# Sparse graph attention: odd pieces of 128 keys as half items in a run of their own

**Profile.** How to read it: one execution, slowest core, us unless ns; L and a number is a source line. 1 busy time by engine, 2 the same in 40 slices (tenths; PEclk the granted TensorE clock), 3 DMA queues, 4 the chain that set the end, 5 groups by cost and what they waited for, 6 DMA issues and landing times. The chain is left out here.

```text
span 2021.4 us, 53813 instructions
## 1 busy us (share of the span) xinstructions
PE 1896.2 (94%) x17562; PEld 1578.1 (78%) x17562; DVE 1298.4 (64%) x3153; ACT 958.7 (47%) x2209; POOL 472.1 (23%) x587
## 2 busy tenths in 40 slices
PE   5999994589999999999999689999999999999997
PEld 4777773367777777777778578888888888888886
DVE  6998856367777777777777745555555555555453
ACT  3222223368787877777777633233333222233221
POOL 0244340344444544444444300000000000000000
PEclk9999997699999999999999789999999999999999
DMA  9999936798887798877776201001000000000000
GB/s 369 393 399 389 360 134 236 256 317 274 281 269 238 250 292 259 265 238 242 222 229 206 67 22 32 32 32 31 31 31 31 26 29 29 31 28 24 31 11 21
DMA packets 177746, 336.57 MB, mean 167 GB/s; under 512 B 52755, under 2 KB 115235, under 8 KB 168992
## 3 DMA queue, kind: packets, MB, share of 16 engines
q0 software_dynamic: 50464, 146.28, 22.9%
q1 hardware_dynamic: 103952, 148.45, 21.1%
q10 hardware_dynamic: 23280, 41.21, 5.8%
HBM read 327.67 MB, written 60.10 MB: 192 GB/s over the span
## 5 line engine op out<-in xcount | busy, mean ns | idle before, releaser
L789 POOL DMA_INDIRECT kv<-kv_tab,att_rec x334 | 338.5, 1013 | 334.4 <-PE att_o_ps L884 145.2
L1204 PE MATMUL ff_hid_ps<-ff_hT,ff_high 128*128 128x256 f32 x2048 | 370.7, 282 | 1.7 <-DVE ff_hT L1354 1.7
L1280 ACT ACTIVATE it_tile<-ff_hid_ps,ff_b 128x256 f32<-128x256 f32 x256 | 107.5, 471 | 476.2 <-PE ff_hid_ps L1204 476.2
L1204 PEld LDWEIGHTS ff_hid_ps<-ff_hT,ff_high 128*128 128x128 f32 x2048 | 320.6, 189 | 9.5 <-DVE ff_hT L1354 2.1
L1220 PE MATMUL ff_w_ps<-ff_high,ff_hid 128*128 128x512 f32 x1024 | 323.1, 396 | 0.0
L912 ACT ACTIVATE att_kT<-att_tr_ps 128x512 f32<-128x512 f32 x330 | 200.5, 607 | 190.8 <-PE att_tr_ps L837 190.8
L1204 PE MATMUL ff_hid_ps<-ff_hT,rest_w1T 128*128 128x256 f32 x1024 | 288.2, 281 | 0.0
L1402 DVE TENSOR_TENSOR ff_hid<-it_tile,ff_hid 128x512 fp32r<-128x512 f32 x128 | 88.5, 692 | 286.2 <-ACT ff_hid L1283 280.9
L837 PE MATMUL att_tr_ps<-att_ident,kv 128*128 128x128 f32 x1320 | 217.6, 288 | 52.0 <-DMA kv<-kv_tab,att_rec 48.2
L925 ACT ACTIVATE att_s<-att_s_ps,att_negm 128x256 f32<-128x256 f32 x652 | 259.5, 509 | 0.0
L989 DVE TENSOR_REDUCE att_gmax<-att_s_ps 128x4 f32<-128x1024 f32 x164 | 200.6, 1223 | 70.6 <-ACT att_s L925 44.5
(11 more groups left out here) (204 smaller groups left out, 2586.3 us busy)
## 6 DMA issues: line engine op xcount, KB each, us to landing
qkv_adj<-in_adj_tab SPq DMA_DIRECT2D x64, 1024.0 KB, 9.6
att_qT<-q_tab SPq DMA_DIRECT2D x165, 128.0 KB
ctx_items<-att_orun SPq DMA_DIRECT2D x162, 130.0 KB
kv_tab<-qkv_kv ACTq DMA_DIRECT2D x7, 2056.0 KB, 23.7
qkv_x<-in_xT ACTq DMA_DIRECT2D x8, 1024.0 KB, 12.9
q_tab<-qkv_q ACTq DMA_DIRECT2D x8, 1024.0 KB, 26.3
it_reset<-in_x SPq DMA_DIRECT2D x16, 512.0 KB, 3.4
ff_cx<-ctx_items SPq DMA_DIRECT2D x62, 130.0 KB, 2.7
```

The source lines that it names most:

```text
L789: return pool.indirect_dma_start(out=out, out_offset=None, in_=src, in_offset=bass.IndirectOffsetOnAxis(ap=index.bitcast(U32), axis=0), ** ...
L1204: mm = pe.matmul(hid_ps[:, n % 2, j * RF:(j + 1) * RF], part(1, k)[:, i, f * P:(f + 1) * P], hT[l][:, i, :], start=(i, l, k) == todo[0], s ...
L1280: ins = act.activation(raw[n % 2][:, cols], hid_ps[:, n % 2, cols], ACT.Relu, bias=b1[:, f:f + 1])
```

**Timings so far.**

- time, median of 3 runs: 2024.57 us (2023.87 to 2027.74)
- the profiled execution: 2023.06 us, span 2021.4 us
- PE (TensorE matmul) busy: 1896.2 us, 94% of the span
- DVE (VectorE) busy: 1298.4 us, 64%
- ACT (ScalarE) busy: 958.7 us, 47%
- POOL (GpSimd) busy: 472.1 us, 23%

**Computes.**

```python
adj = bernoulli(clip(0.00195312 * w[:, None] * w[None, :], 0, 1))   # w[i] ~ (1+i)**-0.5, mean 1
mask = adj + eye(4096)                                # x: 4096 x 512, float32
q, k, v = heads(x @ Wq.T + bq), heads(x @ Wk.T + bk), heads(x @ Wv.T + bv)    # 8 heads of 64
scores = einsum('nhd,mhd->hnm', q, k) / sqrt(64)
attn = softmax(where(mask == 0, -1e9, scores), axis=-1)
ctx = einsum('hnm,mhd->nhd', attn, v).reshape(4096, 512)
h1 = layer_norm(x + ctx @ Wo.T + bo, ln1_g, ln1_b)
out = layer_norm(h1 + relu(h1 @ W1.T + b1) @ W2.T + b2, ln2_g, ln2_b)         # W1: 2048 x 512
```

**Patch.**

`CK`, the pieces of an item, becomes a parameter of `attend`, and it is called twice. The list is now cut into pieces of 128 keys. Where a tile has an odd number of pieces, its odd piece becomes a half item (`CK` = 1) in the first run; an empty half item stands ahead of all. The second run takes the other pieces as items of two. A half item is complete by itself: it has no running maximum and no fading of the result before; its maxima are stored beside its result. The feed-forward stage loads two results for each tile and joins them with weights exp(maximum - greater maximum) (`maxima`, `shares`, `divide`). A tile without an odd piece takes the empty half item, and one without full items an empty place. The core of the diff:

```diff
+            link(dve.tensor_scalar(gi[:, :], gi[:, :], 1, None, op0=ALU.arith_shift_right))
...
+            link(dve.scalar_tensor_tensor(odd[:, :], full[:, :], -2.0, gf[:, :], op0=ALU.mult, op1=ALU.add))
+            link(dve.scalar_tensor_tensor(cum_odd[:, :], cum_full[:, :], -2.0, cum[:, :], op0=ALU.mult, op1=ALU.add))
...
+            link(dve.tensor_scalar(past[0:T, 1:1 + IMAX], iota_item[0:T, :], end[:, 0:1], None, op0=ALU.is_ge))
+            link(dve.tensor_scalar(half_past[0], iota_item[0:T, 0:HMAX], end[:, 1:2], None, op0=ALU.is_ge))
+            link(dve.tensor_scalar(half_past[1], iota_item[0:T, 0:HMAX], end[:, 4:5], None, op0=ALU.is_ge))
+            link(dve.tensor_scalar(odd_of[0:T, :], ones[0:T, :], end[:, 2:3], None, op0=ALU.mult))
+            link(dve.tensor_scalar(size_of[:, :], ones[0:T, :], end[:, 3:4], None, op0=ALU.mult))
...
+            link(dve.tensor_scalar(rnd[:, 0:HMAX // NB], iota_item[:, 0:HMAX:NB], cum_odd[:, T - 1:T], None, op0=ALU.is_le))
+            link(dve.tensor_reduce(need[:, 1:2], rnd[:, 0:HMAX // NB], AX.X, ALU.add))
+            link(dve.tensor_scalar(need[:, 0:2], need[:, 0:2], 2.0, None, op0=ALU.max))
...
-                dve.wait_ge(tile_sum, 2 * len(TILES))
...
+def attend(nc, CK, kv, spread, q_tab, kv_tab, rec_tab, it_tile, it_rec, it_reset, count_of, most, ctx_out, ident_in, which_in):
...
+    KEYS = CK * P
+    alone = CK == 1
+    TU = HP * CK // 4
+    PAIRS = HP // TU
...
+                row = sp.value_load(it_rec[0:1, bass.ds(it.i, 1)], min_val=0, max_val=(2 * IMAX + T) * P)
+                sp.dma_start(rec[it.b][:, :], rec_tab[bass.ds(row, KEYS), :].rearrange("(p c) r -> p (c r)", c=CK)).then_inc(rec_in[it.b], 16)
...
-                sp.dma_start(ctx_out[bass.ds(it.i * P, P), :], orun[it.b % R3][:, :, :].rearrange("p h d -> p (h d)"))\
-                    .then_inc(ctx_stored[it.b % R3], 16)
+                first = it.b // SET * SET
+                at = it.k * NB + first
+                sp.dma_start(ctx_out[bass.ds(at * P, SET * P), :].rearrange("(i p) f -> p i f", p=P),
+                             left[:, first % slots:first % slots + SET, :]).then_inc(ctx_stored[first % slots // SET], 16)
...
+                    at, c = (u * PAIRS + n // CK) * P, n % CK
                     mm = pe.transpose(tr_ps[:, n * P:(n + 1) * P], kv[it.b][:, c, at:at + P], ident[:, :])
...
-            def probT(it, j):
...
-                for n in range(HB * CK):
-                    m, c = j * HB + n // CK, n % CK
-                    mm = pe.transpose(pT_ps[:, j, n * P:(n + 1) * P], s[it.b % R2][:, m, c * P:(c + 1) * P], ident[:, :])
+                    pe.wait_ge(pT_read, (it.i - 1) * TU + n + 1)
+                for at in range(PAIRS * CK):
+                    m, c = n * PAIRS + at // CK, at % CK
+                    mm = pe.transpose(pT_ps[:, n, at * P:(at + 1) * P], s[it.b % R2][:, m, c * P:(c + 1) * P], ident[:, :])
...
-                probT(it, 0)
-                probT(it, 1)
-                keysT(it.ahead(3), 1)
+                for n in range(TU):
+                    probT(it, n)
+                if TU > 1:
+                    keysT(it.ahead(3), 1)
                 scores(it.ahead(2))
                 values(it)
...
                 act.wait_ge(stat_done, it.i + 1)
-                if it.reused(NB):
-                    act.wait_ge(o_done, it.i - NB + 1)
-                act.activation(alpha[it.b][:, :], mdiff[it.b][:, :], ACT.Exp, scale=SCALE).then_inc(alpha_done, 1)
+                if not alone:
+                    if it.reused(NB):
+                        act.wait_ge(o_done, it.i - NB + 1)
+                    act.activation(alpha[it.b][:, :], mdiff[it.b][:, :], ACT.Exp, scale=SCALE).then_inc(alpha_done, 1)
...
-                dve.tensor_reduce(gmax[it.b][:, :], s_ps[:, it.b % R2, :, :].rearrange("p j (u k) -> p (j u) k", k=KEYS), AX.X, ALU.max)\
+                dve.tensor_reduce(gmax[it.b][:, :].rearrange("p (j u) -> p j u", u=HB), s_ps[:, it.b % R2, :, 0:HB * KEYS].rearrange("p j (u k) -> p j u k", k=KEYS), AX.X, ALU.max)\
                    .then_inc(max_done, 1)
                 dve.wait_ge(max_done, it.i + 1)
+                if alone:
+                    dve.tensor_scalar(negm[it.b][:, :], gmax[it.b][:, :], -SCALE, None, op0=ALU.mult).then_inc(stat_done, 1)
+                    return
+                reset = it_reset[:, bass.ds(it.i, 1)]
...
             def merge(it):
                 dve.wait_ge(pv_done, (it.i + 1) * U)
-                new = orun[it.b % R3][:, :, :].rearrange("p m v -> p (m v)")
-                dve.tensor_tensor(new, new, o_ps[:, 0:HP * (DK + 1)], ALU.add).then_inc(o_done, 1)
+                if alone:
+                    if it.reused(slots):
+                        dve.wait_ge(ctx_stored[it.b // SET], it.k * 16)
+                    dve.tensor_copy(most_of(it), gmax[it.b][:, :])
+                    dve.tensor_copy(orun(it), o_ps[:, 0:LEFT]).then_inc(o_done, 1)
+                else:
+                    dve.tensor_copy(most_of(it), mrun[it.b][:, :])
+                    dve.tensor_tensor(orun(it), orun(it), o_ps[:, 0:LEFT], ALU.add).then_inc(o_done, 1)
...
                 at = it.i * PER + AHEAD
-                fade(it, at)
+                if not alone:
+                    fade(it, at)
...
-                    wait_alone(sp, passed, (cn_done, g))
+                    wait_alone(sp, passed, (cn_done, g), (wo_done, g * TF))
...
-                        row = sp.value_load(it_last[0:1, bass.ds(g * (2 * TF) + (2 * t + n), 1)], min_val=0, max_val=(IMAX - 1) * P)
-                        sp.dma_start(cx[n * QT:(n + 1) * QT, t, :, :, :].rearrange("q j c v -> q j (c v)"),
-                                     ctx_items[bass.ds(row, P), :].rearrange("(j q) f -> q j f", q=QT)).then_inc(cx_in, 16)
+                        for k in range(2):
+                            row = sp.value_load(it_last[0:1, bass.ds(g * (2 * TF) + (2 * t + n), 1), k], min_val=0, max_val=(IMAX + HMAX - 1) * P)
+                            sp.dma_start(cx[k][n * QT:(n + 1) * QT, t, :, :],
+                                         ctx_items[bass.ds(row, P), :].rearrange("(j q) f -> q j f", q=QT)).then_inc(cx_in, 16)
...
+            def shares(g):
+                act.wait_ge(rl_done, g * RL + 3)
+                act.activation(share[:, :, :, :, :], share[:, :, :, :, :], ACT.Exp, scale=SCALE).then_inc(share_done, 1)
...
+            def maxima(g):
+                dve.wait_ge(cx_in, (g + 1) * (4 * TF * 16) - 4 * 16)
+                if first(g):
+                    dve.wait_ge(first_in, 4 * 16)
+                else:
+                    dve.wait_ge(cn_done, g)
+                link_rl(dve.tensor_tensor(top[:, :, :, :], most_of(0), most_of(1), ALU.max), g * RL + 1)
+                for k in range(2):
+                    dve.tensor_tensor(share[:, k, :, :, :], most_of(k), top[:, :, :, :], ALU.subtract).then_inc(rl_done, 1)
...
             def divide(g, b):
...
+                dve.wait_ge(share_done, g + 1)
+                for k in range(2):
+                    for j in range(2):
+                        ms = slice(j * HB, (j + 1) * HB)
+                        dve.tensor_tensor(sums[:, k, :, :, ms], heads_of(k)[:, :, :, ms, DK - j * DK], share[:, k, :, :, ms], ALU.mult)\
+                           .then_inc(rl_done, 1)
+                dve.wait_ge(rl_done, g * RL + 7)
+                link_rl(dve.tensor_tensor(top[:, :, :, :], sums[:, 0, :, :, :], sums[:, 1, :, :, :], ALU.add), g * RL + 8)
+                link_rl(dve.reciprocal(top[:, :, :, :], top[:, :, :, :]), g * RL + 9)
+                flat = lambda ap: ap.rearrange("p t n m -> p (t n m)")
+                link_rl(dve.tensor_tensor(share[:, :, :, :, :].rearrange("p k t n m -> p k (t n m)"),
+                                          share[:, :, :, :, :].rearrange("p k t n m -> p k (t n m)"),
+                                          flat(top[:, :, :, :]).unsqueeze(1).broadcast_to([P, 2, TF * 2 * HP]), ALU.mult), g * RL + 10)
                 if not (isinstance(g, int) and g < 2):
                     dve.wait_ge(stored, (g - 1) * 16)
                 for t in range(TF):
+                    link_rl(dve.tensor_tensor(heads_of(1)[:, t, :, :, :], heads_of(1)[:, t, :, :, :],
+                                              share[:, 1, t, :, :].unsqueeze(3).broadcast_to([P, 2, HP, DK + 1]), ALU.mult), g * RL + 11 + t)
+                of = lambda j: slice(j * HB, (j + 1) * HB)
+                to = lambda t, j: cn[:, t, :].rearrange("p (u n j d) -> p j n u d", u=HB, n=2, j=2)[:, j, :, :, :]
+                for t in range(TF):
                     for j in range(2):
-                        ms = slice(j * HB, (j + 1) * HB)
-                        ins = dve.tensor_tensor(cn[:, t, :].rearrange("p (u n j d) -> p j n u d", u=HB, n=2, j=2)[:, j, :, :, :],
-                                                cx[:, t, :, ms, j:j + DK], rl[:, t, :, ms].unsqueeze(3).broadcast_to([P, 2, HB, DK]), ALU.mult)
```

(89 more changed lines are left out.)

250 lines of the change are left out of this document (135 added, 115 removed).

**Estimate beforehand.** The prediction took TensorE to bound attention's whole items and the feed-forward stage, and ScalarE the half items. Its terms, -58 + 25 + 20 + 3 - 5 = -15 us, gave 2010 us, range 1976 to 2044.

**After the run.** The edit hardly moved the run time (-0.23%).

After the change the kernel takes 2021.24 us (median of 12 runs, 2018.48 to 2025.07), against 2025.71 us for the kernel before on the same chips. The ratio is 0.9977, with a 95% interval of 0.9968 to 0.9985: faster by 0.23%. The profiled execution's span is 2016.9 us, 4.5 less than 2021.4 before.

A forecast was written before the change was run, and what follows sets the result against it.

The forecast's parts named there:

- Whole items: Attention's second run: 39 of 162 full items go at 4.56 us each, saving 178 us.
- Half items: Attention's first run: 42 half items, ScalarE needing 2.7 us each, 2.85 with waits, cost 120 us.
- half items held at 3.5 us by latency: Attention's first run: latency sets 3.5 us an item, 147 us instead of 120; ending slower had chance 0.32.
- Second fill: Attention's second run fills and drains again, losing 25 us; the first fills a little faster: net +25 us.
- Join in the groups: Feed-forward stage: VectorE's added multiplies and additions idle TensorE about 1.3 us in each of 15 groups, +20 us.
- Entry: From attention's last store to the first hidden-layer matmul: 3 us more.
- Listing stage: Ahead of attention: VectorE's wait for the item sums goes, but ScalarE's zeroing ends nearly as late, -5 us.
- the items net: Attention: 178 us saved on full items against 120 us for half items, a gain of 58 us.

**Why the prediction missed: the gain was given back by half items of 3.33 us and by the join.**

The main cause of the small gain: the change takes 42 whole items (of 256 keys) out of attention, worth 194.5 us, but the run of half items (of 128 keys) that replaces them costs 165.8 us with its handover, and the feed-forward stage loses 28.8 us where it joins the results. With 4.6 us won ahead of attention, 4.5 us are left. The half items cost that much because each waits for its feeding, the gathers of keys and values and the loads of queries: TensorE has 2.62 us of work for one and takes 3.33. The prediction forecast a gain of 15 us, 2010 us, with a range of 1976 to 2044; measured were 2021.24 us, a gain of 0.23% by the ratio (0.9977, 0.9968 to 0.9985). Term by term:

- **Whole items.** The forecast: 39 of 162 go at 4.56 us, 178 us. 42 went, at 4.63 us: 194.5 us. The kernel runs them in rounds of six, which the forecast counted for the half items and not here. This erred the other way by 16.5 us and by luck hid most of the next miss. The number of odd tiles had been estimated from the edge weights, 38; 42 half items, the empty one among them, mean 36 to 41.
- **Half items: the step that failed.** The forecast let ScalarE set the pace at 2.7 us, with waits 2.85, so 120 us for 42. The measured rate is 3.33 us, 140 us in all, 20 more. ScalarE's own work was 2.14 us an item; its four exponentials over 128 columns took 1.14 us together, not 1.44. TensorE had the most to do, 2.62 us, so the work was near the forecast, and the term that failed is the waits: 0.15 us had been put in, without a source, and TensorE waited 0.64. The forecast had named half items held at 3.5 us by latency as a way to lose, and 3.33 is most of the way there.

  What was not priced is the feeding. SyncE issues the loads of each half item's record and queries 1.3 to 1.4 us apart and the store of three in about 2 us, 10.1 us for three items. GpSimd's gathers wait for one of six places. With whole items both streams had 4.56 us for an item. In 70 us from the middle of that run (440 to 510 us) TensorE waited 5.8 us for gathers and 7.6 for the loads of queries that SyncE issues behind a store. With twelve places for gathered half items, two more items of lead and stores of six results instead of three the first were gone, the second had grown to 14.0 us in the same 70, and a half item took 3.58 us; with only the store moved to GpSimd's queue the second were gone, the first had grown to 13.2 us in the same 70, and a half item took 3.53; with both edits it took 3.08, and the kernel 2026.45 us instead of 2046.9 with the twelve places alone. So two in-order streams held it together, and relieving one moved the wait to the other. At 3.08 us TensorE still waits 0.37 us an item for loads of queries that land late; why they do was not found.
- **Second fill.** Forecast 25 us net. The first run with its handover lasts 165.8 us, 25.8 more than 42 x 3.33. As a remainder it came out as forecast.
- **Join in the groups.** Forecast 1.3 us of TensorE idle in each of 15 groups, 20 us; measured 1.43 a group, 21.4 us. The sum was met, but only 0.84 us of it are that idle time. The mechanism of this part was the one forecast: arithmetic of VectorE behind the landing of a store, ahead of TensorE's transposes; it grew by 2.9 us there, not 3.3. The other 0.6 us a group are TensorE's matmuls taking longer (689.56 us instead of 682.22 over 13 groups), which the forecast did not have, so that the sum fits is in part luck. With the arithmetic left out and the loads kept (the half items' results are then missing from the output), a group fell from 53.91 to 52.78 us and the kernel to 2000.57, beside 2022.34 for the kernel before; with the wait for the store moved behind two multiplies that don't need it, to 53.36 us and 2012.58. About 0.3 us a group stayed with the loads in place, all of it in longer matmuls; their cause was not separated.
- **Entry.** (From the last store of attention to the first matmul of the hidden layers.) Forecast 3 us; measured 7.4. The eight loads and the chain from maxima to sums stand open there, since nothing of an earlier group covers them. With the join's arithmetic left out the entry took 36.4 us instead of 42.5; that kernel also does a piece of VectorE's preparation (2.29 us) behind the division again, as the kernel before did, where the changed one does it ahead.
- **Listing stage.** Forecast -5, measured -4.6: VectorE ends its list at 337.7 us, but ScalarE's zeroing of the gather buffers ends only at 351.7.

The ledger with the measured terms: -194.5 + 140 + 25.8 + 21.4 + 7.4 - 4.6 = -4.5 us. The sum of the forecast was -58 for the items net, +25, +20, +3 and -5. Of the 10.5 us between the two sums the entry makes 4.4 and the items net 3.5, only because 16.5 us of the 20 that the half items cost too much were hidden by the whole items.

The exponential of the join's weights makes ScalarE change function tables in every group. The table loads of the changed kernel take 1283 ns each (23 from 1300 to 1900 us, two in a group), while ScalarE waits for TensorE most of the time. In a group VectorE's first multiply waits for the landing of an earlier group's store (0.61 us on average over 13 groups) and not for the exponential, so they cost nothing on the path there. The Trainium skill, "ScalarE: Activation LUTs", section "What ACT_TABLE_LOAD costs", states the same 1283 ns and a drain of some 1380 ns besides; the trace agrees with the first, and shows no such pause here: an instruction of the hidden layers ends at 1484.54 us, the load runs from 1484.56 to 1485.84, and the exponential starts at 1485.86.

**What to carry to other kernels.**

When work is cut into smaller items, price each stream that feeds an item, with its register loads, waits and stores, and not only the engines' busy times. The fixed part of a load doesn't halve with the item: SyncE's loads came 1.3 to 1.4 us apart for half items, and the two loads of a whole item 1.35 us (issued at 702.77 and 704.12 us in the kernel before). Where two in-order streams are both near the limit, relieving one alone can show nothing or even a loss, as the wait moves to the other; change both before a theory of feeding is dropped. The Trainium skill, "DMA: Bandwidth & Descriptors", section "Rules for kernel authors", says that spreading transfers over issuing engines saves only issue time and no bandwidth. No run here shows the part on bandwidth. Moving the store of half items from SyncE to GpSimd took TensorE's waits for queries away (7.6 of 70 us in the middle of that run), and its waits for GpSimd's gathers grew from 5.8 to 13.2 us: the engine that took the store over had no room either. Work that waits for a landing should hold only what needs it: moving one wait behind two multiplies took 0.55 us off each group. And where the profile names an engine that the program has waited for already, or none, look at the landings: here they showed that the waits ahead of the scores were all for loads of queries.

**What the runs showed of the hardware.**

TensorE ran slower behind its long waits. With twelve places for gathered half items instead of six it once waited 4.20 us ahead of the scores; its timeline behind that wait (start us, duration us, instruction, idle time before it):

```profile
444.63 0.60 PE L930 MATMUL att_s_ps<-att_ident_b,att_maskT 128*128 128x256 bf16 x2 [4.20 <-issue]
...
447.29 1.12 PE L914 MATMUL att_tr_ps<-att_ident,kv 128*128 128x128 f32 x4
...
451.40 0.66 PE L914 MATMUL att_tr_ps<-att_ident,kv 128*128 128x128 f32 x4
```

Four transposes took 1.12 us at 447.29 and 0.66 us at 451.40. Busy time and granted clock (PEclk) of the two stretches:

```profile
core 0: us, PE busy (x) PEld busy (x) DVE busy (x) ACT busy (x) POOL busy (x), PEclk, DMA share, GB/s
444.60:448.50 3.90, 3.87 (x40) 3.02 (x41) 1.68 (x6) 0.00 (x0) 0.00 (x0) 0.50 0.45 144
451.00:458.00 7.00, 6.89 (x114) 5.52 (x114) 5.15 (x17) 4.91 (x15) 2.72 (x5) 1.00 0.41 113
```

The granted clock was 0.50 behind the wait, the level of 1.2 GHz, and 1.00 afterwards, the level of 2.4 GHz. Over 400 to 520 us it was 0.89 there. In the changed kernel, with six places, it was 0.98 over 440 to 510 us, where the waits were 0.8 to 1.5 us. So a late feed cost its wait and a slow stretch behind it: with twelve places TensorE was busy 2.93 us for a half item (98.26 us over 33.5), in the changed kernel 2.62.
